# Three steps of a weight quantiser moved from VectorE to GpSimd in an eight-core transformer kernel

**Profile.** How to read it: one execution, slowest core, us unless ns; L and a number is a source line. 1 busy time by engine, 2 the same in 40 slices (tenths; PEclk the granted TensorE clock), 3 DMA queues, 4 the chain that set the end, 5 groups by cost and what they waited for, 6 DMA issues and landing times.

```text
span 281.8 us, 4680 instructions; the slowest of 8 cores (276.9 to 281.8 us)
## 1 busy us (share of the span) xinstructions
PE 239.3 (85%) x1686; PEld 174.9 (62%) x1687; DVE 211.1 (75%) x506; ACT 139.3 (49%) x260; POOL 108.4 (38%) x106
## 2 busy tenths in 40 slices
PE   1789988988887878167879999999979989899993
PEld 0443433334435743045658879898969989789992
DVE  7787789999984989999999856684962444558554
ACT  2437776888874546234555472654412323262320
POOL 6714181000020004689989994987650000100000
PEclk9999999999997999859999999999986999999999
DMA  5999300000000000000000000000000000000000
GB/s 115 248 290 306 103 1 4 1 3 1 3 0 2 2 0 0 0 1 2 0 0 2 1 2 0 2 0 0 2 0 2 1 2 0 0 1 20 1 0 22
DMA packets 9847, 8.06 MB, mean 29 GB/s; under 512 B 3488, under 2 KB 8672, under 8 KB 9824
## 3 DMA queue, kind: packets, MB, share of 16 engines
q1 hardware_dynamic: 9392, 7.74, 10.4%
q10 hardware_dynamic: 432, 0.02, 0.1%
HBM read 7.46 MB, written 0.26 MB: 27 GB/s over the span
## 4 chain that ended last, share of the span: by engine, by line
PE 59%; DVE 20%; POOL 7%; ACT 6%; issue 4%; DMA 2%; SPq 1%; ACTq 0%; DVEq 0%; POOLq 0%
PE bank L1057 51%; PE bank L1302 3%; POOL left L529 3%; DVE fsum L929 2%; ACT right L617 2%; DVE right L756 2%; DVE xn L792 2%; POOL left L533 1%; DVE NM L828 1%; DMA left<-in_L_attn_W_o_u 1%; PE bank L1355 1%; DVE fmin L922 1%; DVE fmax L923 1%; DVE right L744 1%; POOL left L520 1%
## 5 line engine op out<-in xcount | busy, mean ns | idle before, releaser
L1057 PE MATMUL bank<-right 128*32 128x256 f32 (+3 forms) x495 | 52.7, 356 | 6.2 <-DVE NM L828 2.2
L828 DVE TENSOR_REDUCE NM<-bank 128x1 f32<-128x512 f32 x64 | 40.6, 683 | 6.8 <-PE bank L1057 6.8
L1057 PEld LDWEIGHTS bank<-right,left 128*128 128x128 f32 x320 | 39.0, 199 | 6.0 <-DVE left L936 3.6
L1057 PEld LDWEIGHTS bank<-right 128*32 128x32 f32 (+2 forms) x496 | 20.0, 102 | 35.4 <-DVE NM L828 10.3
L1057 PE MATMUL bank<-right,left 128*128 128x65 f32 x320 | 39.7, 281 | 1.9 <-DVE left L936 1.9
L617 ACT ACTIVATE right<-bank 128x512 f32<-128x512 f32 x64 | 34.6, 593 | 7.8 <-PE bank L1057 7.5
L529 POOL TENSOR_TENSOR left<-left,frec 128x1024 f32<-128x1024 f32 x16 | 30.6, 1910 | 4.4 <-DVE frec L930 4.3
L1057 PE MATMUL bank<-right,w 128*128 128x256 f32 x128 | 30.6, 382 | 0.3 <-DVE right L1023 0.3
L661 ACT ACTIVATE left<-left 128x1024 f32<-128x1024 f32 x16 | 16.9, 1058 | 25.0 <-POOL left L522 25.0
L1023 DVE TENSOR_TENSOR right<-right,bank 128x256 f32<-128x256 f32 x32 | 13.3, 421 | 18.0 <-ACT right L706 17.9
L706 ACT ACTIVATE right<-bank 128x256 f32<-128x256 f32 x32 | 12.2, 384 | 27.0 <-PE bank L1057 22.2
(11 more groups left out here) (209 smaller groups left out, 413.8 us busy)
## 6 DMA issues: line engine op xcount, KB each, us to landing
w<-in_L_ffn_W SPq DMA_DIRECT2D x2, 1024.0 KB, 11.4
left<-in_L_attn_Wq SPq DMA_DIRECT2D x1, 512.0 KB, 5.7
left<-in_L_attn_Wk SPq DMA_DIRECT2D x1, 512.0 KB, 6.9
wv<-in_L_attn_Wv SPq DMA_DIRECT2D x1, 512.0 KB, 5.3
wo<-in_L_attn_Wo SPq DMA_DIRECT2D x1, 512.0 KB, 6.7
right<-NMT SPq DMA_DIRECT2D x32, 1.0 KB
left<-in_L_wmod SPq DMA_DIRECT2D x1, 384.0 KB, 6.8
xin<-in_L_attn_x SPq DMA_DIRECT2D x1, 256.0 KB, 3.7
```

Source lines behind the costliest of these rows:

```text
L828: nc.vector.tensor_reduce(NM[:, i, h:h + 1], bank[u % 3][:, :], AX.X, ALU.max, negate=True).then_inc(S["s1_red"], 1)
L1057: return nc.tensor.matmul(o, l, r, start=start, stop=stop)
```

**Timings so far.**

| | before |
|---|---|
| median of 3 runs (lowest to highest) | 283.84 us (283.25 to 309.56) |
| profiled execution, its own time | 283.51 us |
| its span on the slowest core | 281.8 us (all cores: 276.9 to 281.8) |
| granted TensorE clock, over all cores | 0.959 to 0.973 |
| busy, share of the span | PE 85%, DVE 75%, ACT 49%, POOL 38% |
| chain that ended last | PE 59%, DVE 20%, POOL 7%, ACT 6%, issue 4% |

**Reference program.**

```python
BLOCK = 16
_GRID = jnp.array([0.0, 0.5, 1.0, 1.5, 2.0, 3.0, 4.0, 6.0], dtype=jnp.float32)
_MID = jnp.array([0.25, 0.75, 1.25, 1.75, 2.5, 3.5, 5.0], dtype=jnp.float32)

def fp4_quant_dequant(x):
    shape = x.shape
    xb = x.reshape(shape[:-1] + (shape[-1] // BLOCK, BLOCK))
    scale = jnp.max(jnp.abs(xb), axis=-1, keepdims=True) / 6.0
    scale = jnp.maximum(scale, jnp.float32(1e-12))
    xn = xb / scale
    idx = jnp.searchsorted(_MID, jnp.abs(xn))
    q = _GRID[idx] * jnp.sign(xn) * scale
    return q.reshape(shape)

def fp4_linear(x, w):
    return jnp.einsum('bsk,nk->bsn', fp4_quant_dequant(x), fp4_quant_dequant(w))

# layer 0
x = x + ga * attn(h)                       # 16 heads of 8, softmax over 512 keys
h = _layernorm(x) * (1 + cb) + sb
gate, y = fp4_linear(h, w_gate), fp4_linear(h, w_up)      # w: 352 x 128 each
x = x + gb * fp4_linear(jax.nn.silu(gate) * y, w_down)    # w: 128 x 352
# layer 1: linear attention of 16 heads, then 8 experts, top 2
```

**Patch.** The last three steps of the weight quantiser (add the rounding constant times the block's power of two, subtract it again, multiply by the scale) move from VectorE to GpSimd, and in the list from behind the last maxima to unit 16, behind `gate_wo1`. GpSimd has no fused form here, so VectorE's sixth step, which clamps the power of two at 1, also multiplies by the constant (one instruction as before), and GpSimd adds and subtracts the product. GpSimd waits for each of its steps before the next. With the three gone from `late`, the transposes of the weights and their copies come three s2 pairs earlier in the list.

```diff
         if u == S2_FROM:
-            order += [("cols1", 0), ("gates1", 0), ("gate_wo1", 0)]
+            order += [("cols1", 0), ("gates1", 0), ("gate_wo1", 0)] + [("quant_w", n) for n in range(FIRST_QUANT, QUANT_STEPS)]
...
-    late = [("quant_w", n) for n in range(FIRST_QUANT, QUANT_STEPS)] + [("late", n) for n in range(len(LATE))] + [("gate0", 0)]
+    late = [("late", n) for n in range(len(LATE))] + [("gate0", 0)]
...
@@ GpSimd
+            def quant_w(n):
+                qv, qc, qt = (t.rearrange("p (b k) -> p b k", k=BLK) for t in quant_w_scratch)
+                if n == FIRST_QUANT:
+                    pool.wait_ge(S["wm_ready"], 1)
+                    step(nc.gpsimd.tensor_tensor(qt, qc, qv, ALU.add))
+                elif n == FIRST_QUANT + 1:
+                    step(nc.gpsimd.tensor_tensor(qv, qt, qc, ALU.subtract))
+                elif n == FIRST_QUANT + 2:
+                    nc.gpsimd.tensor_tensor(wq4.rearrange("p (b k) -> p b k", k=BLK), qv,
+                                            scale[:, 0:WCOLS // BLK].unsqueeze(2).broadcast_to([P, WCOLS // BLK, BLK]), ALU.mult).then_inc(S["wq_ready"], 1)
@@ VectorE
-            def quantize(src, dst, n, nb, scratch, ready, at=0):
+            def quantize(src, dst, n, nb, scratch, ready, at=0, handed=None):
...
                 dve.wait_ge(S["dve_step"], m)
+                if handed is not None:
+                    nc.vector.tensor_scalar(qc, qc, 1.0, magic, ALU.max, ALU.mult).then_inc(handed, 1)
+                    yield
+                    return
                 m = mark(nc.vector.tensor_scalar(qc, qc, 1.0, None, ALU.max))
...
-                    under_way["w"] = quantize(blocks(raw_w), blocks(wq4), P, WCOLS // BLK, quant_w_scratch, S["wq_ready"])
-                next(under_way["w"])
+                    under_way["w"] = quantize(blocks(raw_w), blocks(wq4), P, WCOLS // BLK, quant_w_scratch, S["wq_ready"], handed=S["wm_ready"])
+                if n < FIRST_QUANT:
+                    next(under_way["w"])
```

More of the change, by code:

```diff
@@ L255 @@
     set_ps set_ev late_ps late_ev s1_ps s1_red nm_ready nmT_ps nmT_ready s2_ps exp_done pv_done ot_ready oT_ps y_ready
-    wq_ready wd_ready yT_ps yT_ready at_ps
+    wm_ready wq_ready wd_ready yT_ps yT_ready at_ps
     var_f rstd_f hq_ready hqT_ps hqT_ready gu_ps sg_ready hh_ready hq2_ready hdT_ps hdT_ready dn_ps dn_added
@@ L533, in f_sum @@
                 nc.gpsimd.tensor_scalar(F, F, 3.0e38, EPS_F, ALU.min, ALU.max).then_inc(S["feat_ready"], 1)
-            own = dict(consts=consts, consts2=consts2, rows0=rows0_gates, cols1=cols1_more, gates1=gates1, gate0=gate0, norm_q=power("q"), norm_f=power("f", 2), norm_a=power("a", NT), norm_m=power("m", 2),
+            own = dict(consts=consts, consts2=consts2, rows0=rows0_gates, cols1=cols1_more, gates1=gates1, gate0=gate0, quant_w=quant_w, norm_q=power("q"), norm_f=power("f", 2), norm_a=power("a", NT), norm_m=power("m", 2),
                        gate_wo1=gate_wo1, f_shift=f_shift, f_sum=f_sum)
```

**Outcome.** New time over old: 1.0174, so slower.

The changed kernel takes 288.73 us as a median of 4 runs (287.24 to 289.33), against 283.72 us for the kernel before: a ratio of 1.0174, with a 95% interval from 1.0121 to 1.0228. That is 4.9 us slower (0.0174 x 283.7), by more than the spread of the runs; whether it is more than 2%, the interval leaves open. One of the four executions of the kernel before (309.56 us) was in a slower state of the chip, and all ratios are of fast executions alone and not exactly the quotients of the medians.

What follows compares the result with a forecast made beforehand. The prediction took TensorE to set the pace where work is taken away and VectorE to lie nearly on the path where GpSimd gains it: 283.8 - 0.3 + 0.6 = 284.1 us, between 282.3 and 286.2.

Steps and rivals of the forecast that it cites:

- the loss beside GpSimd: VectorE's small SBUF work at 43 to 51 us: one delay of 0.9 us, adding 0.6 us at the end.
- Freed time on VectorE is worth nothing: Weight quantiser's last three steps: 4.0 us off VectorE gain 0.3 us at most, as TensorE sets the pace there.
- GpSimd is in time with the weights: Moved steps behind the gate of wo: 7.7 us, ending near 51, more than 20 us before the result is wanted.
- rival for a slower end: Two or three small VectorE instructions each wait out a 2.6 us GpSimd step: about 6 us, 290 us; over 2% slower: 3%.
- Two thirds of the delay reach the end: VectorE, nearly full from 42 to 72 us: of the 0.9 us delay beside GpSimd, 0.6 us reaches the end.
- The earlier transposes: TensorE between 80 and 88 us: its short waits shrink with the transposes gone earlier, for about 282.5 us.

**Why the prediction was wrong.**

The prediction was 284.1 us, between 282.3 and 286.2. The kernel takes 288.73 us, slower by 4.9 us.

The main cause is one VectorE instruction of 128 x 8 elements. The subtraction of the third pair of row maxima was issued 0.1 us after GpSimd had begun the first moved step and took 2.46 us instead of 0.17 us, on all 8 cores. TensorE, which needs the maxima to free its score banks, stood idle for 2.77 us, and its granted clock then fell to 0.57 over the next 8 us on the slowest core and to 0.79 on the others. The failed step of the prediction is its charge for the loss beside GpSimd: one delay of 0.9 us, two thirds of it at the end, and nothing for the clock. With GpSimd's steps kept off the subtractions and the weight transposes at their old place, the kernel took 283.30 us against 283.01 us, a ratio of 1.0005 (0.9985 to 1.0025).

Point by point:

- **Freed time on VectorE is worth nothing: right.** The prediction gave at most 0.3 us for the 4.0 us of quantiser steps taken off VectorE. With the hold and the new list order taken away, the move brought nothing that can be measured (1.0005).
- **GpSimd is in time with the weights: right.** It was done at 50.5 us (estimated: 51), with 7.2 us for the three steps (estimated: 7.7).
- **The loss beside GpSimd: the mechanism was right, the size was the failed term.** The prediction saw in the kernel before that a cast of the maxima took 1.04 us beside GpSimd instead of 0.17, and charged one such delay of 0.9 us. But that cast had met only the rest of GpSimd's gating of wo. In the trace before, the next row of VectorE is the subtraction, at 43.08 us, just where GpSimd would start its next step if it had one. Issued just behind the start of that step, it waited for the whole of it: 2.46 - 0.17 = 2.3 us. The prediction looked for a small instruction further on and missed the one at the seam. Its rival for a slower end (290 us) priced whole steps, but two or three of them, and a time over 2% slower had a chance of 3%.
- **Two thirds of the delay reach the end: wrong.** The prediction knew that VectorE works 27.90 of 30 us in this stage. With so little slack there was nothing to take a third of the delay up, and all of it reached the last maxima: with TensorE's idle time filled by unused matmuls, so that the clock stayed up, they still came about 2.3 us later.
- **The clock was not in the sum at all.** From the third subtraction to the last took 29.7 to 30.0 us before and 30.8 to 31.9 us after, so 0.8 to 2.2 us more from the nearest to the farthest pair of cores. With 20 unused matmuls in TensorE's idle time the granted clock stayed at 1.00, this stretch was back at 29.7 to 30.0 us on seven cores, and the kernel took 286.41 us (1.0120 against 1.0174) although TensorE did more. (These two intervals overlap; the stage shows it, not the time.)
- **The earlier transposes were named as a possible gain: the sign was wrong.** With them three s2 pairs earlier, the stage behind the maxima grew from 16.7 or 16.8 to 17.45 us on all cores but one. Back at their old place they gave 0.25% while the hold was there (1.0174 to 1.0149) and 0.8% without it (1.0083 to 1.0005). The intervals leave room for one and the same size. The stage itself shows 0.7 us (0.25%); what a larger size would consist of is open. That ScalarE's exponents are starved while TensorE does transposes and output projection close together is likely, since ScalarE waited 1.11 us for TensorE there, but it was not tested.

So for the core that ends last: 2.3 us of hold, 0.8 to 2.2 us of clock and 0.7 us of order make 3.8 to 5.2 us, around the 4.9 us measured. What stays open is how much the slowest core adds by chance: the stretch behind the layer-0 attention takes 187.3 us on some cores and 190.6 on others, in the kernel before as in the changed one, with a lower granted clock near 210 us where it is the longer. In the same way the stage behind the maxima was 1.3 us longer than on the rest on one core of the kernel before, and on three of eight when both losses were taken away, with a granted clock of 0.91 instead of 1.00.

These are ScalarE's exponents in the stage behind the maxima, in the changed kernel:

```profile
79.99 0.60 ACT L629 ACTIVATE right<-bank 128x512 f32<-128x512 f32 x1
81.69 1.34 ACT L629 ACTIVATE right<-bank 128x512 f32<-128x512 f32 x2 [1.11 <-PE bank L1074]
```

The rule behind the hold is in the Trainium skill, page "SBUF — State Buffer", section "Who interferes with whom": VectorE and GpSimd share one pair of SBUF ports, a VectorE instruction with two SBUF inputs contends with a GpSimd instruction that reads SBUF, and the later of the two is blocked until the first has finished. The trace agrees: the subtraction has both inputs in SBUF and ended 0.02 us after GpSimd's step, while on two cores of the experiments where it was issued 0.01 or 0.02 us ahead of a GpSimd step it took 0.17 us; the reductions from PSUM and the product with one PSUM input kept their 0.6 and 0.22 us.

**What to carry to other kernels.**

When work goes to GpSimd, look at each VectorE cast or operation with two SBUF inputs that falls beside it, however small: here its price was the rest of the GpSimd instruction that it met (0.9 us for the cast, 2.3 us for the subtraction), and the first instruction behind a seam between two GpSimd steps can meet a whole one. If VectorE's small result feeds TensorE, add the clock: here a hold of 2.3 us cost up to 2.2 us more. A wait on a semaphore that starts GpSimd just behind the small instruction removed the hold and the fall of the clock behind it at no cost that could be measured, and moving the work brought nothing as long as TensorE set the pace where the work had been.

**What the runs showed of the hardware.**

- A single GpSimd addition of 1.90 us, put beside the wrong instruction, cost a 283 us kernel 3.7 us (1.0132).
- TensorE's granted clock fell from 1.00 behind one idle time of 2.8 us on all eight cores, and, with the single GpSimd addition, behind one of 2.1 us on five of seven, inside a stage where it was busy for 26.24 of 30 us in the kernel before. With 0.58 us idle at the same place it stayed at 1.00 on all seven cores that had it. So the program with the single addition loses 0, about 1.2 or about 2.1 us there from core to core.
- No single idle time marks the fall: in the kernel before, TensorE waited for 1.17, 0.49 and 0.55 us between 83 and 89 us on all eight cores, and on one of them its granted clock was 0.65 from 86 to 88 us and 0.50 from 88 to 90 us, on the other seven 1.00.
- A GpSimd operation on 128 x 1120 fp32 took 2.54 us with two full inputs and 2.10 us with one of them repeated over each block, where VectorE took 1.32 us for either.
